# A four-layer conditional sequence model on one core: the second attention applies its softmax sums to the result, and the second projection is made ready inside the feed-forward stage before it

### What does this kernel compute?

```python
# L2: 16 heads of 32 columns
scores = jnp.einsum('bhqd,bhkd->bhqk', q / math.sqrt(HEAD_DIM), k)
scores = scores + attention_bias
scores = jnp.where(src_mask, -jnp.inf, scores.astype(jnp.float32))
probs = jax.nn.softmax(scores, axis=-1).astype(v.dtype)
ctx = jnp.einsum('bhqk,bhkd->bhqd', probs, v)
x = x + (ctx @ Wo + bo)
h = _ln(x) * g2 + beta2
ff = _gelu2(h @ W1 + b1) @ W2 + b2
...
# L3
h = layernorm(x, gamma1, beta1)
Q, K, V = (h @ Wq + bq), (h @ Wk + bk), (h @ Wv + bv)      # each split into 16 heads
scores = jnp.einsum('bhqd,bhkd->bhqk', Q, K) / np.sqrt(D_HEAD)
scores = jnp.where(causal, scores, -jnp.inf)
attn = jax.nn.softmax(scores, axis=-1)
ctx = jnp.einsum('bhqk,bhkd->bhqd', attn, V)
x1 = x + (ctx @ Wo + bo)
h2 = layernorm(x1, gamma2, beta2)
ff = jax.nn.gelu(h2 @ W1 + b1, approximate=False) @ W2 + b2
```

### What does the change do?

- The causal attention is a function of its own. Weights are transposed unscaled, straight from the exponentials (ring of 8 tiles). Sums are kept for 16 tiles of a phase and inverted at once; GpSimd widens the inverses, TensorE transposes them (two 128x128 for each result of 256 queries), ScalarE copies them out, VectorE multiplies the result by them and GpSimd adds the bias. Values times weights are issued in 5 pieces at odd tiles, not in 11 at tiles 0 to 10; values have two buffers.
- During the last 512 rows of `feed_forward(0)`, `project_head` loads and splits wq and wk and prepares the first 512 rows of `project` (loading, layer norm, transposes, both parts). `project` then loads and splits wv alone. In its loop the transposes start one product earlier, and the last product follows the last transpose.
- The scale of wq is applied while it is split, without a pass of its own.
- In both feed-forward stages VectorE splits the first W1 and W2 pieces behind the normalisation of the first rows, not ahead of it.
- The first mask of the biased attention is loaded at the end of `front`.

```diff
+    def high_part(self, act, g, i):
+        if i == 0:
+            act.wait_ge(self.loaded[g], DMA * (self.loads_before[g] + len(self.groups[g])))
+        _, high, _, raw, scale = self.groups[g][i]
+        act.activation(high, raw, ACT.Copy, scale=scale).then_inc(self.rounded, 1)
+
+    def low_part(self, dve, g, i):
+        _, high, low, raw, scale = self.groups[g][i]
+        dve.wait_ge(self.rounded, self.until(g) - len(self.groups[g]) + i + 1)
+        if scale == 1.0:
+            dve.tensor_tensor(low, raw, high.bitcast(F32), ALU.subtract).then_inc(self.split, 1)
+        else:
+            dve.scalar_tensor_tensor(out=low, in0=raw, scalar=scale, in1=high.bitcast(F32), op0=ALU.mult,
+                                     op1=ALU.subtract).then_inc(self.split, 1)
...
+            with ExitStack() as both:
+                head = self.project_head(both)
+                with ExitStack() as memory:
+                    self.feed_forward(memory, 0, head)
+                with ExitStack() as memory:
+                    self.project(memory, head)
...
-                self.attention(memory, 1)
+                self.causal_attention(memory)
...
-                load_mask(0)
...
+    def causal_attention(self, memory):
...
+        WEIGHTS, SHIFTED = 8, 4
+        PIECES = (3, 5, 7, 9, 11)
+        sb = lambda name, shape, dt=F32: memory.enter_context(nc.sbuf_tensor(f"{name}1", shape, dt))
...
-                            mm = pe.transpose(psum[:, turn_bank(u, half), at:at + P], normal[:, u % SLOTS, P * k:P * (k + 1)],
+                            mm = pe.transpose(psum[:, turn_bank(u, half), at:at + P], weights[:, u % WEIGHTS, P * k:P * (k + 1)],
...
-                def weigh(it, phase, piece):
+                def weigh(it, g, phase, piece):
+                    tiles = lambda which: 2 * (PHASES[phase][which] + 1)
+                    parts = [(which, k) for which in range(2) for k in range(tiles(which))]
...
+                    count = len(parts) // len(PIECES)
+                    for which, k in parts[count * piece:count * (piece + 1)]:
+                        last = k == tiles(which) - 1
+
+                        at = P if last else 0
                         for j in range(HG):
-                            mm = pe.matmul(psum[DH * j:DH * (j + 1), WEIGHT[number % 2], at:256],
-                                           values[:, k, DH * j:DH * (j + 1)],
-                                           turned[:, phase % 2, j, base(pair) + k, at:256],
-                                           start=k == 0, stop=k == tiles(pair) - 1,
-                                           tile_position=(0, DH * j))
-                        if k == tiles(pair) - 1:
-                            mm.then_inc(weighted, 1)
+                            pe.matmul(psum[DH * j:DH * (j + 1), WEIGHT[which], at:256],
+                                      values[:, g % 2, k, DH * j:DH * (j + 1)],
+                                      turned[:, phase, j, base(phase, which) + k, at:256],
+                                      start=k == 0, stop=last, tile_position=(0, DH * j))
+                    for which, k in parts[count * piece:count * (piece + 1)]:
+                        if k != tiles(which) - 1:
+                            continue
+                        pe.wait_ge(widened, 2 * it + phase + 1)
+                        for half in range(2):
+                            at = 8 * which + 4 * half
+                            mm = pe.transpose(psum[:, WEIGHT[which], 256 + P * half:256 + P * (half + 1)],
+                                              inverse_wide[:, phase, at:at + HG, :].rearrange("p h d -> p (h d)"),
+                                              ident[:, :])
+                        mm.then_inc(weighted, 1)
...
+                        if u % NU in PIECES:
+                            phase_before(it, u, first, lambda it2, phase: weigh(
+                                it2, g if u >= NU else g - 1, phase, PIECES.index(u % NU)))
...
-                def invert(it, u, number):
-                    dve.wait_ge(exped, number + 1)
-                    dve.reciprocal(inverse[:, u % 8:u % 8 + 1], total[:, u % 8:u % 8 + 1]).then_inc(inverted, 1)
+                def invert(it, phase):
+                    number = 2 * it + phase
+                    dve.wait_ge(exped, NU * (number + 1))
+                    need(dve, widened, number - 1)
+                    dve.reciprocal(inverse[:, phase, :], total[:, phase, :]).then_inc(inverted, 1)
+
+                def take(it, phase):
+                    number = 2 * it + phase
+                    dve.wait_ge(inverse_out, number + 1)
+                    need(dve, result_out, number - 1)
+                    dve.tensor_tensor(scaled[:, phase, :, :], psum[:, WEIGHT[0]:WEIGHT[1] + 1, 0:256],
+                                      inverse_rows[:, phase, :, :], ALU.mult).then_inc(taken, 1)
...
+                        if u % NU == 2:
+                            phase_before(it, u, first, invert)
+                        if u % NU == 14:
+                            phase_before(it, u, first, take)
...
-                    need(act, normed, number + 1 - SLOTS)
-                    act.activation(weights[:, u % SLOTS, 0:n], shifted[:, u % SLOTS, 0:n], ACT.Exp,
...
+                def take_inverse(it, phase):
+                    number = 2 * it + phase
+                    act.wait_ge(weighted, 2 * (number + 1))
+                    need(act, taken, number - 1)
+                    act.activation(inverse_rows[:, phase, :, :], psum[:, WEIGHT[0]:WEIGHT[1] + 1, 256:512], ACT.Copy
+                                   ).then_inc(inverse_out, 1)
...
-                def normalise(it, u, number):
...
+                def widen(it, phase):
...
-                    pool.tensor_scalar(normal[:, u % SLOTS, 0:n], weights[:, u % SLOTS, 0:n], inverse[:, u % 8:u % 8 + 1],
-                                       1.0, ALU.mult, ALU.mult).then_inc(normed, 1)
-
...
+                    pool.tensor_copy(inverse_wide[:, phase, :, :],
+                                     inverse[:, phase, :].unsqueeze(2).broadcast_to([P, 16, DH])).then_inc(widened, 1)
...
+                    pool.tensor_tensor(result[:, phase, :, :].rearrange("p w q -> p (w q)"),
+                                       scaled[:, phase, :, :].rearrange("p w q -> p (w q)"),
+                                       v_bias[:, bass.ds(it, 1)].broadcast_to([P, 512]), ALU.add).then_inc(result_out, 1)
...
                 def final(sp, project):
+                    sp.dma_start(self.mask_u8[:, :, :].bitcast(I32), ins["mask"][0].rearrange("(t p) k -> p t k", p=P)
+                                 ).then_inc(self.mask_in, DMA)
...
+        def sp(sp, f, free, stored, wo_free):
+            if f != 1:
+                return
+            sp.wait_ge(*free)
+            head.weights.load(sp, 0)
+            sp.wait_ge(*stored)
+            sp.dma_start(rows[:, 0, :, :], self.rows[1][0:TB, :].rearrange("(t p) d -> p t d", p=P)
+                         ).then_inc(head.rows_in[0], DMA)
+            sp.wait_ge(*wo_free)
+            head.weights.load(sp, 1)
+            for dst, src in ((gamma[:, :], ins["L3_gamma1"]), (beta[:, :], ins["L3_beta1"]),
+                             (head.qk_bias[:, 0:DC], ins["L3_bq"]), (head.qk_bias[:, DC:2 * DC], ins["L3_bk"])):
+                sp.dma_start(dst, src).then_inc(head.constants_in, DMA)
+
+        def pe(pe, c, banks):
+            if c == 0:
+                pe.wait_ge(head.normed, TT)
+            need(pe, head.affine_made, c - 1)
+            for t in range(TT):
+                mm = pe.transpose(psum[:, banks[c % 2], P * t:P * (t + 1)], rows[:, 0, t, P * c:P * (c + 1)], ident[:, :])
+            mm.then_inc(head.turned, 1)
...
+        def act(act, f, banks):
+            if 3 <= f < 3 + 2 * DC:
+                head.weights.high_part(act, *divmod(f - 3, DC))
+            if f == 11:
...
+                for c in range(DC):
+                    act.wait_ge(head.turned, c + 1)
+                    need(act, head.xt_low, c - 1)
+                    act.activation(affine[:, c % 2, :], psum[:, banks[c % 2], :], ACT.Identity, bias=beta[:, c:c + 1],
+                                   scale=gamma[:, c:c + 1]).then_inc(head.affine_made, 1)
...
+        def dve(dve, f):
+            chain = Chain(dve, head.vec, max(0, min(2 * (f - 4), 2 * TT)))
+            if 4 <= f < 4 + 2 * DC:
+                head.weights.low_part(dve, *divmod(f - 4, DC))
...
+            if 12 <= f < 12 + TT:
+                t = f - 12
...
+                for c in range(DC):
+                    dve.wait_ge(head.high, c + 1)
+                    dve.tensor_tensor(xt_l[:, c, :], affine[:, c % 2, :], xt_h[:, c, :].bitcast(F32), ALU.subtract
+                                      ).then_inc(head.xt_low, 1)
...
+        weights = Weights(self, proj.weight_groups("L3_", "v"))
```

(150 more changed lines are left out.)

426 lines of the change are left out of this document (185 added, 241 removed).

### Where does the old version spend its time?

How to read it: one execution, slowest core, us unless ns; L and a number is a source line. 1 busy time by engine, 2 the same in 40 slices (tenths; PEclk the granted TensorE clock), 3 DMA queues, 4 the chain that set the end, 5 groups by cost and what they waited for, 6 DMA issues and landing times. The chain is left out here.

```text
span 4275.9 us, 79780 instructions
## 1 busy us (share of the span) xinstructions
PE 3985.2 (93%) x25128; PEld 2997.4 (70%) x25192; DVE 2597.1 (61%) x5330; ACT 2088.8 (49%) x3818; POOL 1671.6 (39%) x1521
## 2 busy tenths in 40 slices
PE   5998899999999969999999699899999969999999
PEld 3777566666666648888888577555555558888887
DVE  8995788888888844333332333588888753333332
ACT  4332788887888832111111222588888831111121
POOL 2110889788888722222221000355555501111111
PEclk7999999999999989999999899999999989999999
DMA  6877999999999940010000477532333230000000
GB/s 224 288 275 266 373 332 332 334 334 321 337 330 328 318 145 30 30 33 31 30 30 10 172 278 283 180 136 112 117 131 112 96 136 30 30 30 30 30 30 20
DMA packets 388048, 714.69 MB, mean 167 GB/s; under 512 B 32068, under 2 KB 184644, under 8 KB 387672
## 3 DMA queue, kind: packets, MB, share of 16 engines
q1 hardware_dynamic: 385896, 708.32, 46.6%
q10 hardware_dynamic: 1776, 1.84, 0.1%
HBM read 517.07 MB, written 192.98 MB: 166 GB/s over the span
## 5 line engine op out<-in xcount | busy, mean ns | idle before, releaser
L2228 DVE TENSOR_TENSOR ff_act_l<-ff_act_full,ff_act_h 128x512 fp32r<-128x512 f32 x256 | 220.0, 859 | 992.7 <-POOL ff_act_h L2196 992.7
L551 POOL TENSOR_TENSOR bias<-bias,mask 128x1024 f32<-128x1024 f32 x384 | 813.5, 2158 | 6.8 <-DMA bias<-bias 4.6
L2163 ACT ACTIVATE ff_act_full<-psum,ff_b 128x512 f32<-128x512 f32 x256 | 176.6, 690 | 1243.5 <-PE psum L92 1243.5
L444 DVE CUSTOM_DVE_ANT_0 shifted<-psum,bias 128x1024 f32<-128x1024 f32 x512 | 620.6, 1212 | 61.8 <-PE psum L376 49.1
L2196 POOL TENSOR_SCALAR ff_act_h<-ff_act_full 128x512 fp32r<-128x512 f32 x256 | 162.9, 636 | 1237.9 <-ACT ff_act_full L2163 1237.9
L498 ACT ACTIVATE weights<-shifted,least 128x1024 f32<-128x1024 f32 x512 | 589.9, 1152 | 91.1 <-DVE least L444 82.0
L386 PE MATMUL psum<-ident,weights 128*128 128x128 f32 x4096 | 557.2, 279 | 8.8 <-issue 4.9
L386 PEld LDWEIGHTS psum<-ident,weights 128*128 128x128 f32 x4096 | 445.2, 141 | 163.1 <-issue 136.8
L1015 POOL TENSOR_SCALAR normal<-weights,inverse 128x896 f32<-128x896 f32 (+7 forms) x512 | 381.9, 749 | 317.7 <-DVE inverse L936 229.2
L961 ACT ACTIVATE weights<-shifted,least 128x896 f32<-128x896 f32 (+7 forms) x512 | 396.5, 775 | 80.3 <-DVE least L917 66.5
L917 DVE CUSTOM_DVE_ANT_0 shifted<-psum,ahead 128x896 f32<-128x896 f32 (+7 forms) x512 | 381.8, 746 | 58.3 <-PE psum L836 40.8
(11 more groups left out here) (226 smaller groups left out, 7046.8 us busy)
## 6 DMA issues: line engine op xcount, KB each, us to landing
bias<-bias SPq DMA_DIRECT2D x512, 512.0 KB, 5.7
k_stack<-k_stack_rows SPq DMA_DIRECT2D x128, 512.0 KB, 6.8
q_stack_rows<-out_h SPq DMA_DIRECT2D x128, 256.0 KB, 2.4
q_stack_rows<-out_l SPq DMA_DIRECT2D x128, 256.0 KB, 2.5
k_stack_rows<-out_h SPq DMA_DIRECT2D x128, 256.0 KB, 2.7
k_stack_rows<-out_l SPq DMA_DIRECT2D x128, 256.0 KB, 2.8
q_pair<-q_stack_rows SPq DMA_DIRECT2D x64, 512.0 KB, 6.2
q_stack<-q_stack_rows SPq DMA_DIRECT2D x64, 512.0 KB, 6.5
```

Source lines behind the costliest of these rows:

```text
L444: dve.tensor_tensor_reduce(out=shifted[:, u % 2, :], in0=psum[:, bank:bank + 2, :].rearrange("p b n -> p (b n)"), in1=bias[:, u % RING, :] ...
L551: pool.tensor_tensor(bias[:, u % RING, :], bias[:, u % RING, :], mask[:, tile, :], ALU.add).then_inc(summed, 1)
```

### How long did it take before?

| What | Before |
|---|---|
| Time, median of 3 runs (lowest to highest) | 4280.22 us (4279.99 to 4281.3) |
| The profiled execution: its own time; its span | 4277.65 us; 4275.9 us |
| TensorE busy; share of the span | 3985.2 us; 93% |
| VectorE (DVE) busy; share | 2597.1 us; 61% |
| ScalarE (ACT) busy; share | 2088.8 us; 49% |
| GpSimd (POOL) busy; share | 1671.6 us; 39% |
| Granted TensorE clock, mean | 0.974 of full speed |

### Faster or slower?

The kernel now needs 1.3% less time.

The kernel takes 4224.35 us (median of 4 runs, 4222.29 to 4226.33), before 4280.76 us in the runs beside it: a ratio of 0.9866, 95% interval 0.9849 to 0.9883. The span of the profiled execution fell from 4275.9 to 4223.6 us, by 52.3 us.

A forecast was written before the change was run, and what follows sets the result against it. The prediction took TensorE to set the pace in every stage touched and counted its waits: −19 − 15 − 26 − 8 − 5 + 3 = −70, so 4210 us, range 4175 to 4245.

The forecast's parts named there:

- Start of the projection: Projection's start: 30.0 us of TensorE waits go, about 11 come back through block changes and wv's load: −19.
- the silent one: Feed-forward stage ahead of the projection: assumed unstated to run as before; the −19 counts no slower matmuls there.
- Loop of the projection: Projection's loop: seven other waits on the low part, 17 us, covered by the product after the last transpose: −15.
- Causal attention: Causal attention: 652 us of TensorE work at 97% busy, not 91%, gives 672 us: −26.
- Both steps: Causal attention: 128 added transposes cost TensorE 18 us, making 652; its busy share rises from 91% to 97%.
- Tail of the attention: End of the causal attention: the longer tail, with its inverses at the end, costs 3 us.
- Splits and mask: Feed-forward starts: later VectorE split shortens waits by about 4 us each, −8; biased attention's 15.4 us mask wait, −5.
- the terms of the preparation: Second projection: −19 at its start, prepared under the last feed-forward rows, and −15 in its loop.

### Why was the prediction right, and where two of its terms were not?

The main cause of the measured 56 us lies around the second projection, where the prediction had put it: its start is prepared under the last feed-forward rows (the gap ahead of its first product fell from 33.9 to 5.7 us), and its loop hardly waits for the low part of x any more (17.2 to 3.6 us). Together these two stretches became 24.8 us shorter, though a loss of 17 to 19 us that the forecast did not have lies mostly in them: the new tiles moved the operands of the first feed-forward stage. The causal attention adds 15.1 us, the splits behind the normalisation 7.5, the early mask 5.2.

- **Start of the projection.** It was said that 30.0 us of waits go and about 11 come back, 19 us in all. That holds for the preparation by itself: with 224 unused bytes that put the operands right, the stretch from the first W1 product to the projection's first product is 21.2 us shorter than before (828.0 to 806.8). As the change stands it is 6.7 us shorter. The step that failed is the silent one that the stage ahead runs as before. The small tiles of the preparation take 288 bytes of each partition, so that W1 and x, and Wo and the attended rows, no longer start at the same remainder of 512 bytes. Their matmuls take 396 ns, not 389, and the step of 128 columns of W1 5.55 us, not 5.44. That the placement is the cause, and not the added work, is shown twice: with only the unused bytes put in the kernel took 4205.48 us, not 4224.35, and 288 unused bytes ahead of x in the kernel before, with no other edit, took 4300.05 us against 4278.49. The rule itself is known in part only. Differences of 288, 320 and 384 bytes were slow (394 to 396 ns), as was one of 32 in the projection of the kernel before (395); none and 512 were not (389); 256 was not tried, so these runs do not tell a remainder of 512 from one of 256. They do not show why it matters. W2's matmuls, whose two tiles start alike in both kernels, went from 389 to 393 ns to 390 to 395, which the rule does not explain. The Trainium skill's page "SBUF — State Buffer", section "Operand start alignment", asks that an operand start at a multiple of its element size, and says that this is about legality, not speed. All these tiles meet that rule.
- **Loop of the projection.** The product behind the last transpose was to cover seven waits of 2.5 us, −15. The waits fell by 13.6 us and the whole stage by 18.1: right. Part of the rest is placement again, this time a gain: the products of wq and wk with the first x tile take 389 to 390 ns, before 394 to 396, about 2 us over 384 of them (an estimate). With the 224 bytes 1.8 us more come back.
- **Causal attention.** It was said that TensorE's work rises by 18 us to 652, that its share rises from 91% to 97% when GpSimd's scaling and the single inversions leave the loop, and that this gives −26 us. Up to its last matmul the attention became 18.4 us shorter (702.2 to 683.8). Both steps failed, in opposite directions, so it is partly luck that the term came out as near as it did. The work fell, by 14.1 us to 624.3: the products with the values, now 16 in a row, not 8, cover 158.6 us, not 189.7, which more than pays for the 28.0 us of the new transposes, and the other transposes and the scores cover 11.0 us less. That the longer rows of products are the reason is argued; no run shows it alone. The share stayed at 91%, for two reasons. First, TensorE stood still for GpSimd for 14.3 us only; its longest waits, 30.7 us for ScalarE's copies, are 31.4 after. They are no fault of one engine: with the copy issued ahead of the exponential they fell to 0.7 us, the waits for VectorE's minima rose from 10.3 to 29.0, and the time stayed (4225.9 us). That fits a ring of three engines that sets the pace together. Second, loop turns took part of the gain back. At a turn TensorE, ScalarE and VectorE stop with no releaser (13.8 us of TensorE in all), and behind one of 4.6 us TensorE's granted clock was 0.50, 1.2 of 2.4 GHz; from 2720 to 3340 us its mean was 0.98, and 1.00 with the loop written out. For the same matmuls TensorE was busy for 624.3 us, and 614.0 without a loop. Written out without a loop, the kernel with the new attention gained 21 to 23 us (4201.08 us) and the one with the old attention 13 (4265.59 us). Without loops the new attention takes 678.9 us and the old one 704.3: 25.4 us less, tail included. In one group of four heads away from turns, TensorE is busy for 38.30 of 41.00 us, before for 39.35 of 42.30, 93% in both; a group takes 40.8 us, not 42.3, which over 16 groups is 23 to 24 us.
- **Tail of the attention.** From the end of its last matmul to the first product of the next stage 17.0 us, before 13.8: +3.3, forecast +3.
- **Splits and mask.** Forecast −8 and −5. The two waits for the normalised rows fell by 4.0 and 4.9 us (8.5 to 4.5, 11.7 to 6.8), as was said: the chain to the first transposes had the split of two pieces in it. The stretches themselves fell by 4.7 and 2.8, and over the executions of all runs by 3.8 and 2.0 on average. The mask gave −5.2; behind it the load of k now ends last (9.3 us).

So the total came out near the forecast because the terms of the preparation were about right, while too much was expected of the attention and the loss by placement was missed.

The products with the values alone, in one group of the attention away from turns (columns PE, PEld, clock, DMA share, GB/s), after the change:

```profile
2754.00:2795.00 41.00, 9.85 (x160) 4.18 (x160) 1.00 0.37 130
```

and in one group before:

```profile
2853.50:2895.80 42.30, 11.93 (x160) 3.15 (x160) 1.00 0.34 126
```

### What carries over to other kernels?

When a change adds small tiles ahead of large ones, compare the mean duration of the untouched matmuls in both traces: 7 ns in 389 cost this kernel 17 to 19 us, and padding got them back. Before a wait is counted as a gain, ask whether the engine that ends it set the pace alone or was one of a ring: here a wait for ScalarE that was taken away (31.4 to 0.7 us) came back as waits for VectorE, and what shortened the attention was TensorE's own work. Loop turns show as stops with no releaser on several engines at once, with the clock at half behind one of them; here they cost 13 us in the slower loop and 21 to 23 in the faster one.

### What did the runs show of the hardware that was not expected?

- A matmul of 128x512 in fp32r whose stationary and moving tiles start at the same remainder of 512 bytes took 389 ns (a difference of 0 or 512, also with all tiles moved by 32 bytes); with differences of 32, 288, 320 and 384 bytes it took 394 to 396 ns. The starts are worked out from the order and the sizes of the kernels' tiles, each counted up to a multiple of 32 bytes; a difference of 256 was not tried.
- A loop turn in the causal attention cost 3.2 to 5.6 us in the new form and 1.8 to 3.4 us in the old one, with stops of up to 4.7 us on TensorE, while ScalarE and VectorE stood still for 2 to 3 us too. Written out, the same code has no such stop. Behind a stop of 4.6 us TensorE's granted clock was 0.50 for the 3.3 us looked at.
